# Edge stage of a graph network in two sweeps: sorted plain scatter and one-hot sums in place of accumulating scatters

## The diff under test

The edge stage becomes two loops over all groups. The first computes the future messages only; their input product comes from a table x W1f + b1f (`tabF`, written in the setup) instead of x. It finds each edge's place in an order by source block (98 blocks of 128 sources) from a histogram made in the setup and running counts, and scatters the message with its source, 80 floats, plainly to that place in `slots`. The second loop does the past side, gathering rows of x W1p + b1p (`tabP`, 128 floats) and adding them to the product with an identity product; beside it, it reads `slots` in tiles of 128 rows, 17 a turn of four groups, and adds each tile to its block of sources by a one-hot product. The four tables, the `equal` products, the ranking scan and the loads of the tables in the node stage are gone. Some products get 96 moving columns instead of 64, and the counting product is bf16.

```diff
+    # setup, for each of 25 chunks of 500 nodes: both tables from one product with [x 1]
+        v = natural(xT_one[:, c * CH:(c + 1) * CH])
+        for q in range(CQ):
+            last = pe.matmul(psAB[q // 2][0:CP, q % 2 * 2 * H:(q % 2 + 1) * 2 * H], v[:, q, :], w1x[:, :],
+                             start=True, stop=True)
...
+    sp.dma_start(tabF_c[c], staged[:, c % 2, 0, :, :]).then_inc(sA_st[c % 2], 16)
+    sp.dma_start(tabP_c[c], staged[:, c % 2, 1, :, :]).then_inc(sA_st[c % 2], 16)
...
+    # first sweep, GpSimd
+    pool.wait_ge(a_sidx, g + 1)
+    pool.wait_ge(a_key, g + 1)
+    pool.wait_ge(a_row, g + 1)
-            pool.indirect_dma_start(
-                out=future[q][:, :],
-                out_offset=bass.IndirectOffsetOnAxis(ap=sidx[:, b, q:q + 1], axis=0),
-                in_=sbuf[:, b, q, :], in_offset=None, compute_op=ALU.add).then_inc(s_sc[q], 16)
+            pool.indirect_dma_start(
+                out=slots_t[:, :],
+                out_offset=bass.IndirectOffsetOnAxis(ap=sidx[:, b, q:q + 1], axis=0),
+                in_=rowsb[:, b, q, :], in_offset=None).then_inc(a_sc[b], 16)
...
+    # first sweep, VectorE
+    def landed(g, pair, b, early, ranked):
+        if not early:
+            dve.wait_ge(a_sc[b], r * scattered[b] + 64 * pair)
+            dve.sem_inc(a_rowgo, 1)
+    def messages(g, b):
+        dve.wait_ge(a_M, g + 1)
+        dve.tensor_tensor(rowsb[:, b, :, 0:D], psM[b][:, 0:TILES * D]..., b2frow..., ALU.add).then_inc(a_row, 1)
+    def step(g, pair, b, early, ranked):
+        dve.wait_ge(a_R, g + 1)
+        dve.tensor_scalar(carry[0:1, :], totals, 0.125, None, ALU.mult).then_inc(a_first, 1)
...
+        dve.tensor_tensor(found[:, b, :, :], psR[b]..., member[:, b, :, :], ALU.mult).then_inc(a_found, 1)
+        if not final(g):
+            front(g + 1, 1 - b, early and b == 0, lambda back: ranked(back - 1))   # one-hots of dst and block
+        dve.wait_ge(a_found, g + 1)
+        dve.tensor_reduce(where[:, b, :], found[:, b, :, :], AX_X, ALU.add).then_inc(a_where, 1)
+        landed(g, pair, b, early, ranked)
+        dve.wait_ge(a_where, g + 1)
+        dve.tensor_tensor(sidx[:, b, :], where[:, b, :], col(floor_t, g), ALU.max).then_inc(a_sidx, 1)
+        if ranked(0):
+            dve.tensor_copy(place_i[:, b, :], where[:, b, :]).then_inc(a_pl, 1)
+            dve.wait_ge(a_pl, 2 * g + 1)
+            dve.tensor_single_scalar(place_i[:, b, :], place_i[:, b, :], P - 1, ALU.bitwise_and).then_inc(a_pl, 1)
+        if not at_zero(g):
+            messages(g - 1, 1 - b)
...
+        dve.wait_ge(a_sl, g + 1)
+        dve.tensor_tensor(hidf[:, b, :], hidf[:, b, :], psF[b][:, :], ALU.max).then_inc(a_hf, 1)
...
+    # second sweep, GpSimd: four buffers of gathered rows
+        if not early:
+            pool.wait_ge(b_P, g - UNROLL + 1)
+        pool.wait_ge(b_gidx, g + 1)
+        for q in range(TILES):
+            pool.indirect_dma_start(
+                out=gbuf[:, j, q, :], out_offset=None, in_=tabP[:, :],
+                in_offset=bass.IndirectOffsetOnAxis(ap=gidx[:, j, q:q + 1], axis=0)).then_inc(b_gat[j], 16)
...
+    # second sweep, VectorE; ks are the group's four or five tiles of slots
+    def pair_one_hot(i, k, early):
...
+        dve.tensor_scalar(onto[:, k % NOH, :], iota_f[:, :], tb[:, k, D:D + 1], shift[:, k:k + 1],
+                          ALU.subtract, ALU.is_equal).then_inc(b_onto, 1)
+    def pair_add(i, k, regs):
+        dve.wait_ge(b_U, PER * i + (k + 1))
+        dve.wait_ge(b_add, PER * i + k)
+        v = wide[D:2 * D, bass.DynSlice(at, P)]
+        dve.tensor_tensor(v, v, psum_of(k), ALU.add).then_inc(b_add, 1)
...
+            one_hot(g + 1, 1 - b, early and j < 1)
+            for k in ks[:2]:
+                pair_one_hot(i, k, early)
...
+            for k in ks[:2]:
+                pair_add(i, k, bl_reg)
+            dve.wait_ge(b_sl, g + 1)
+            dve.tensor_tensor(hidp[:, b, :], hidp[:, b, :], psP[b][:, :], ALU.max).then_inc(b_hp, 1)
+            for k in ks[2:]:
+                pair_one_hot(i, k, early)
+            add_sums(g, b, dve.snap(at_reg[j], min_val=0, max_val=N))
+            for k in ks[2:]:
+                pair_add(i, k, bl_reg)
...
+    # second sweep, TensorE
+            for q in range(TILES):
+                last = pe.transpose(psT[b][0:W + DE, q * P:(q + 1) * P], comb[:, b, q, :], ident[:, :])
+            for k in ks[:2]:
+                pair(i, k, early)                      # psU <- tb[:, k, 0:D], onto
...
+            pe.matmul(psP[b][:, :], ident[:, :], gbuf[:, j, :, :]..., start=True, stop=False, skip_group_check=True)
+            for q in range(TILES):
+                last = pe.matmul(psP[b][:, tile], featT[:, b, tile], w1pe[:, :], start=False, stop=True, ...)
+            for k in ks[2:]:
+                pair(i, k, early)
+            sums(g, b)
```

More of the change, by code:

```diff
@@ L44 @@
 NA = N + SPAN
+MV = 96
+RW = 80
+TILED = -(-E // P)
+DUMP = TILED * P
+TROWS = DUMP + 2 * TILES * P
+UNROLL = 4
+TURNS = -(-GROUPS // UNROLL)
+PER = 17
+PITCH = 20
+TCOLS = TURNS * PITCH
+FLAT = 125
+FCOLS = E // FLAT
+FPART = 5
+FC = FCOLS // FPART
+FG = 16
+HI = 8
+LO = 16
+STAGED = 6400
+FREE = STAGED + 4 * 4 * H
 POOLG = 10
@@ L255, in build @@
+        turn_i = block_i
+        turn_f = tile_i[:, :].bitcast(F32)
+        past_end = acc[:, FREE:FREE + TCOLS]
+        inside = acc[:, FREE + TCOLS:FREE + 2 * TCOLS]
+        tile_f = turn_f[0:1, :]
+        QT = TCOLS // 4
+        (s_float, s_ext, s_rel, s_turn, s_turned, s_rowt, s_row, s_centre, s_wt, s_wtc, s_wc,
+         sA_zero, sA_t, sA_T, s_AB, s_evA, s_evD) = [tsem(f"set{i}") for i in range(17)]
+        s_clear = sem("s_clear")
         sA_pad = sem("sA_pad")
-        s_blki = tsem("s_blki")
@@ L262, in build @@
         s_pad = sem("s_pad")
+        s_wx = tsem("s_wx")
+        s_flat = tsem("s_flat")
+        s_hot = tsem("s_hot")
+        s_hist = tsem("s_hist")
+        s_pre = tsem("s_pre")
+        s_q = tsem("s_q")
+        s_pair = tsem("s_pair")
         s_idx = [tsem(f"s_idx{i}") for i in range(2)]
         sA_x = [tsem(f"sA_x{i}") for i in range(XPARTS)]
-        sA_xT = [tsem(f"sA_xT{i}") for i in range(XPARTS)]
+        sA_st = [tsem(f"sA_st{i}") for i in range(2)]
+        psAB = [bank[2], bank[3]]
+        psHist = bank[5]
         with nc.Block() as block:
@@ L347, in _ @@
                     act.copy(natural(xT_all[:, c * CH:(c + 1) * CH]), slots(bank[c % 2][0:D, 0:CH])).then_inc(sA_T, 1)
+                    if c >= XFIRST + 8:
+                        evict(c - XFIRST - 8)
+                for c in range(CHUNKS - XFIRST - 8, CHUNKS):
+                    evict(c)
             @block.tensor
@@ L368, in turn_indices, with tables, histogram @@
                     last.then_inc(s_turn, 1)
-                pe.wait_ge(s_const, 7)
+                def tables(c):
+                    if c == 0:
+                        pe.wait_ge(s_wx, 64)
+                        pe.wait_ge(s_pool, 1)
+                        pe.wait_ge(s_turned, 8)
+                    pe.wait_ge(sA_T, c + 1)
+                    if c >= 1:
+                        pe.wait_ge(s_evA, c)
+                        pe.wait_ge(s_evD, c)
+                    v = natural(xT_one[:, c * CH:(c + 1) * CH])
+                    for q in range(CQ):
+                        last = pe.matmul(psAB[q // 2][0:CP, q % 2 * 2 * H:(q % 2 + 1) * 2 * H], v[:, q, :], w1x[:, :],
+                                         start=True, stop=True)
+                        if q % 2 == 1:
+                            last.then_inc(s_AB, 1)
+                def histogram(h):
+                    pe.wait_ge(s_hot, (HI + LO - 1) * (h + 1) + 2)
+                    for j in range(FC // FG):
+                        last = pe.matmul(psHist[:, 0:LO * FG], hot[h % 2][:, j * HI * FG:(j + 1) * HI * FG],
+                                         low_hot(h)[:, :, j * FG:(j + 1) * FG],
+                                         start=(h == 0 and j == 0), stop=(h == FPART - 1 and j == FC // FG - 1))
+                    last.then_inc(s_hist, 1)
+                pe.wait_ge(s_const, 8)
                 for c in range(XFIRST):
@@ L384, in _ @@
                 last.then_inc(s_rowt, 1)
[L385 to L388, removed]
+                for c in range(CHUNKS):
+                    if XFIRST + 8 + c < CHUNKS:
+                        turn_x(XFIRST + 8 + c)
+                    tables(c)
+                    if c == 3:
+                        pe.wait_ge(s_off, 1)
+                        pe.matmul(bank[4][:, 0:PEG], triu[0:1, :], off[:, :], start=True, stop=True).then_inc(s_offb, 1)
+                    if c in (8, 12, 17, 22):
+                        histogram((8, 12, 17, 22).index(c))
+                histogram(4)
                 pe.wait_ge(s_weights, 16 * len(WEIGHTS))
@@ L460, in _ @@
                 dve.tensor_scalar(rounds_i[:, :], more_i[:, :], 1, None, ALU.add).then_inc(s_row, 1)
[L461 to L469, removed]
```

(219 more changed lines are left out.)

1013 lines of the change are left out of this document (529 added, 484 removed).

## The program it belongs to

```python
future_out = mlp(concat([x[dst], edge_attr]), W1f, b1f, W2f, b2f)      # n2 = dst
future_agg = segment_sum(future_out, src, N)                           # n1 = src
past_out   = mlp(concat([x[src], edge_attr]), W1p, b1p, W2p, b2p)
past_agg   = segment_sum(past_out, dst, N) / max(count(dst), 1)
out = mlp(concat([past_agg, future_agg]), Wc1, bc1, Wc2, bc2) + x
```

## Where the time went without the edit

| what | value |
|---|---|
| time, three runs | 7338.2, 7338.06, 7322.28 us (median 7338.06) |
| span of the profiled execution | 7327.2 us, mean granted TensorE clock 0.766 |
| busy over the span | PE 88%, PEld 78%, DVE 63%, ACT 30%, POOL 78% |
| 1000 to 2000 us (edge stage, ranked groups) | PE 911.62, DVE 724.35, ACT 228.81, POOL 814.40 us busy; clock 0.72 |
| 4000 to 4600 us (edge stage, other groups) | PE 534.00, DVE 208.25, ACT 142.51, POOL 484.73 us busy; clock 0.71 |
| 5050 to 6150 us (layers) | PE 980.43, DVE 787.64, ACT 491.78, POOL 779.34 us busy; clock 0.90 |

### Its profile

How to read it: one execution, slowest core, us unless ns; L and a number is a source line. 1 busy time by engine, 2 the same in 40 slices (tenths; PEclk the granted TensorE clock), 3 DMA queues, 4 the chain that set the end, 5 groups by cost and what they waited for, 6 DMA issues and landing times. The chain is left out here.

```text
span 7327.2 us, 155016 instructions
## 1 busy us (share of the span) xinstructions
PE 6449.1 (88%) x46552; PEld 5735.4 (78%) x46552; DVE 4589.0 (63%) x17460; ACT 2205.5 (30%) x4851; POOL 5683.8 (78%) x4643
## 2 busy tenths in 40 slices
PE   5999898999889889998889889988879999698895
PEld 4777787878777778877777777877669888598885
DVE  5777777777777777763333333333578777587776
ACT  2222222222222222222222222222454444544444
POOL 5888888888888888888888888888457777577776
PEclk7677767676777777677766766676789999699996
DMA  5232233232323322222222222222333333333332
GB/s 136 34 34 34 34 34 34 34 34 34 34 34 34 34 34 34 34 32 28 27 28 27 28 27 27 27 27 27 99 103 91 86 85 79 85 92 84 84 85 75
DMA packets 715765, 372.48 MB, mean 51 GB/s; under 512 B 549520, under 2 KB 667045, under 8 KB 715155
## 3 DMA queue, kind: packets, MB, share of 16 engines
q0 software_dynamic: 317344, 155.81, 19.5%
q1 hardware_dynamic: 395649, 210.89, 11.3%
q10 hardware_dynamic: 2482, 2.00, 0.1%
HBM read 287.24 MB, written 81.09 MB: 50 GB/s over the span
## 5 line engine op out<-in xcount | busy, mean ns | idle before, releaser
L667 POOL DMA_INDIRECT future<-sbuf,sidx x1564 | 2500.5, 1599 | 487.0 <-issue 452.7
L653 POOL DMA_INDIRECT gbuf<-in_x_dram,gidx x1564 | 1602.7, 1025 | 485.5 <-issue 470.6
L1574 PE MATMUL bank<-rows,at_dst 128*128 128x192 bf16 x12544 | 1340.0, 248 | 0.5 <-ACT rows L1548 0.5
L1574 PEld LDWEIGHTS bank<-rows,at_dst 128*128 128x128 bf16 x12544 | 1065.5, 99 | 13.8 <-ACT rows L1548 1.2
L1548 ACT CAST rows<-bank 128x384 bf16<-128x384 f32 x1568 | 749.6, 478 | 907.2 <-PE bank L1562 906.9
L1466 DVE TENSOR_SCALAR at_dst<-iota,metaf 128x512 bf16<-128x512 f16 x3136 | 983.9, 364 | 46.8 <-PE bank L1574 40.7
L979 PEld LDWEIGHTS bank<-w1pe,featT 96*128 96x128 f32 x3128 | 732.4, 273 | 310.6 <-issue 310.0
L1430 POOL DMA_INDIRECT gb<-h,nidx x604 | 673.1, 1114 | 200.9 <-issue 181.9
L979 PE MATMUL bank<-w1pe,featT 96*128 96x128 f32 x3128 | 825.3, 358 | 0.0
L980 PE MATMUL bank<-w1px,srcT 65*128 65x128 f32 x3128 | 825.0, 358 | 0.0
L1430 POOL DMA_INDIRECT gb<-x,nidx x604 | 665.7, 1102 | 204.7 <-issue 180.4
(11 more groups left out here) (257 smaller groups left out, 11074.1 us busy)
## 6 DMA issues: line engine op xcount, KB each, us to landing
laneb<-lanes SPq DMA_DIRECT2D x448, 224.0 KB
gbuf<-in_x_dram,gidx POOLq DMA_INDIRECT x1564
comb<-in_edge_attr_dram SPq DMA_DIRECT2D x391, 64.0 KB
future<-sbuf,sidx POOLq DMA_INDIRECT x1564, 3.1
blkb<-blkrow SPq DMA_DIRECT2D x240, 98.0 KB
future<-zero POOLq DMA_DIRECT2D x16, 800.0 KB, 18.0
fut<-future SPq DMA_DIRECT2D x100, 125.0 KB
gb<-x,nidx POOLq DMA_INDIRECT x608, 2.4
```

The lines of the kernel that those rows point to most:

```text
L653: pool.indirect_dma_start(out=gbuf[:, b, q, :], out_offset=None, in_=x[:, :], in_offset=bass.IndirectOffsetOnAxis(ap=gidx[:, b, q:q + 1], ...
L667: pool.indirect_dma_start(out=future[q][:, :], out_offset=bass.IndirectOffsetOnAxis(ap=sidx[:, b, q:q + 1], axis=0), in_=sbuf[:, b, q, :], ...
L1574: last = pe.matmul(psN(i, c), at_dst[:, t % DR, c * P:(c + 1) * P], rows16[:, j % AR, t % 2, :], start=(b == 0 and c % 2 == 0), stop=(b == ...
```

## A guess before measuring

GpSimd was taken to bound the old edge stage at 13.0 us a group; sweeps of 8.2 and 9.4, 17.6 us, replace it: +1800 us over 391 groups, setup +60, loads -10, giving 9180 us, range 8350 to 10100.

## Timing with the edit

Change in run time: +44.2%.

The kernel after takes 10568.02 us (10564.92 to 10573.55), the kernel before 7333.71 us beside it: 1.4418 times as long, 95% interval 1.4397 to 1.4438. The forecast of slower held, the size did not: 9180 us was forecast, with 10100 us as the upper end.

What follows compares the result with a forecast made beforehand.

Steps and rivals of the forecast that it cites:

- The forecast of slower: Whole kernel: the change makes it slower, chance 0.92, against faster 0.06 and within 0.3% 0.02.
- GpSimd as the limit before: Edge stage before: four gathers and four accumulating scatters with issue gaps fill GpSimd, 13.0 us a group; TensorE 90% busy.
- The prediction's 4960 us: Edge stage before: 391 groups at 13.0 us of GpSimd each were said to make about 4960 us.
- The saved GpSimd time could not be collected: Edge stage: plain scatters remove about 2.1 us of GpSimd a group, but the halves stop overlapping and each gains a wait.
- The first sweep at 8.2 us a group: First loop: four issues at about 1.36 us, landing 1.4, index, place and message operations 1.3; about 8.2 us a group.
- The second sweep at 9.4 us a group "at the clock of before": Second loop: TensorE and VectorE take turns, about 9.4 us a group at the old clock; GpSimd would need only 5.5.
- a further 1 us was taken off for pipelining: Second loop: the last term, identity and w1pe products, was put at 3.2 us "less what pipelining hides"; total about 9.4.
- Setup and rest: Outside the edge loops: tables and histogram add about 60 us; lost loads of four partial sums give back about 10.

## Afterwards

### Why the prediction was right in direction and too small

**The main cause.** The kernel before overlapped everything in one loop that was as long as GpSimd's eight indirect DMAs, 12.97 us a group; with its accumulating scatters made plain (they then overwrite, so the sums are lost) it kept that overlap and took 6546.69 us instead of 7340.04. The change took the same cheaper scatters but split the loop in two that run one after the other, 8.15 and 12.69 us a group, and each is bound by a chain between engines instead of by GpSimd. That is 8166 us of edge stage in place of 5070. With the messages made ahead of the wait for landed scatters, the later one-hots made earlier and TensorE's waits in the second sweep filled with products that nobody reads, which held its clock there at 0.99, the kernel took 8383.35 us. So 2185 us of 3228 lay in the order of the two chains and in the clock that went with it. The other 1043 us stayed with two loops in a row, tiles added by products and a longer setup (155 us of it). That they must stay is not shown: the second sweep still had 4.0 us a group of TensorE's waits and their filling, and the first ran at 0.72.

**GpSimd as the limit before: right.** The prediction read it from GpSimd's two groups of transfers filling 500 of 500 us. A plain scatter in the old kernel alone gave 793 us, although TensorE was 90% busy there. The prediction's 4960 us for 391 groups of 13.0 us is a slip, as the product is 5083 (5070 were measured); nothing else was worked out from it.

**The saved GpSimd time could not be collected: right.** The plain scatter was priced at 1.06 us from a single one in the setup; it took 1.02, against 1.59 before. GpSimd's busy share fell from 78% to 43%, and none of that shortened the kernel. The Trainium skill, page DMA: Bandwidth & Descriptors, section SWDGE vs HWDGE vs iDMA, says that software on GpSimd computes the descriptors of indirect DMAs; the trace agrees as far as it goes: each transfer of 128 rows keeps GpSimd busy for 0.95 to 1.59 us.

**The first sweep at 8.2 us a group: the mechanism right, the size in part by luck.** Issue, landing, message, issue was read from the order of the code, with the landing time of the old gathers: 8.15 us were measured. The terms were 5.4 us for four issues, 1.4 for landing and 1.3 for VectorE's operations; in the period from 1999.99 to 2008.09 us they were 4.9, 1.5 and 1.7 us, the last with 0.9 us between the end of the message operation and GpSimd's next transfer that had no term. The errors cancel. With the message operation moved ahead of the wait the sweep fell to 6.68 us and the kernel to 10000.92 us.

**The second sweep at 9.4 us a group "at the clock of before": wrong, 12.69.** The mechanism, TensorE and VectorE taking turns, was right; two sizes were off. 391 times the 3.29 us missed here is 1286 us of the 1388 by which the time was missed.

- The clock. The sum took the 0.72 of the old loop for granted, but 0.57 was granted. With six products a group that nobody reads put into TensorE's waits, and all else as it was, the clock was 0.93, the sweep 10.04 us a group and the kernel 9544.47 us. A straight line in the inverse of the clock between TensorE's busy time of 8.8 us a group at 0.57 and 5.7 us at 0.92 (without the unread products) puts the loss from 0.72 to 0.57 at about 1.7 us a group, an estimate of 670 us; the same line through the periods, 12.69 us at 0.57 and 10.04 us at 0.93, gives 1.4 us and 560 us. Without this loss the time would have been near 9900 or 10010 us, inside the range.
- The chain. Its four terms were 1.8 us (scaling, maximum and a one-hot behind the past product), 2.6 (two tiles' products and the sums), 2.85 (adds, next one-hots and two more products) and 3.2 (identity product and that with w1pe). That is 10.45 us, and a further 1 us was taken off for pipelining. In the group from 6003.76 to 6015.55 us of the trace after these stretches, one behind the other, took 1.93, 2.8, 3.2 and 3.8 us, 11.8 us; nothing in it bears out the 1 us. They were measured at the lower clock, so this and the item above are in part the same time. One term was missing: once in a turn of four groups VectorE stood about 1.9 us (38.7 us in 20 turns, 0.5 us a group). The trace has two register loads for addresses in this time, 17 registers in 1.34 us and 4 in 0.35 us, which busy counts leave out; with the adding of sorted tiles left out only the second is recorded, and the wait was 0.5 us. TensorE's longest wait for one-hots was 4.0 us.

A wait was paid twice. Making a group's later one-hots ahead of the past product's maximum took only 0.8 us of waits from a group but 2.8 us from its period, since the clock went to 0.79. The Trainium skill, page TensorE: Matmul & The Clock Gate, Part 1: The HAM clock gate (the "warmup" mystery), says that a monitor sets the clock by how busy TensorE has been recently; these runs agree in that the clock went from 0.57 to 0.79, 0.93 and 0.99 as waits were shortened or filled, but TensorE's busy share in the profile does not show it: 70% at 0.57, 69% at 0.79.

**Setup and rest: small.** The setup grew by 155 us where 60 were forecast; the stages behind the edges gave back 16 where 10 were forecast.

### What to carry to other kernels

Before a loop is split to relieve its fullest engine, add up what each new loop needs by itself: the engines that were hidden behind the full one each come up again, and two loops in a row pay twice for what one overlapped. In a loop where TensorE waits for another engine in every group, do not price its products at the clock of a fuller loop; give the time at both levels, and put the wider of the two into the range. Look at where a wait for a landed DMA stands in an engine's order: one operation moved ahead of it was worth 567 us here.

### What was not expected of the hardware

Work that nobody reads made the kernel faster: 2342 more matmul records in the second sweep (15830 against 13488) and 1024 us less time. The clock did not follow TensorE's busy share alone: the old loop had 0.71 at 90% busy, the second sweep 0.57 at 70%, the same sweep with early one-hots 0.79 at 69%, and with f16 products in the waits 0.93 at 73%. What tells these apart was not isolated. The shares are not shares of the same work, either: the 13488 products of the second sweep kept TensorE busy for 3463 us at 0.57 and for 2693 us at 0.79. A plain indirect scatter occupied GpSimd 0.97 us at the median with 320-byte rows and 0.98 us with 256-byte rows, an accumulating one of 256-byte rows 1.57 us; gathers of 512-byte rows 0.955 us, of 256-byte rows 0.98 us, so at these lengths the rows' length did not matter and the adding did.
